# Hadamard weight transform moved beside self-attention, and feature attention reordered, in a four-layer decoder

**Trace summary.** One profiled execution on the slowest core, in us unless ns is written; L12 is line 12 of the kernel. 1 busy time (PEld: TensorE's weight loads), 2 busy tenths in 40 slices (PEclk: granted clock), 3 DMA queues, 4 the chain that ended last, 5 costly groups with the idle time before them and its releaser, 6 DMA issues. The chain is left out here.

```text
span 2774.0 us, 44376 instructions
## 1 busy us (share of the span) xinstructions
PE 2365.3 (85%) x16006; PEld 1263.1 (46%) x16006; DVE 1698.1 (61%) x2455; ACT 1173.9 (42%) x2466; POOL 1304.1 (47%) x726
## 2 busy tenths in 40 slices
PE   2787999996998989799998698899899997662778
PEld 2453444453555556244444454455344444331444
DVE  5656666644666767766562665867766652559665
ACT  2345454553443433354544343433345453332343
POOL 4340788882000544388877000454588885033310
PEclk9977999997999989799999799989799998785779
DMA  3011000001221011000000121011000000201011
GB/s 68 16 50 58 1 2 1 1 1 43 60 61 52 1 56 54 1 2 1 1 1 1 56 62 37 17 54 40 1 1 1 2 1 17 65 17 22 15 33 48
DMA packets 70414, 71.09 MB, mean 26 GB/s; under 512 B 34134, under 2 KB 51634, under 8 KB 69782
## 3 DMA queue, kind: packets, MB, share of 16 engines
q1 hardware_dynamic: 70238, 68.73, 8.5%
HBM read 65.86 MB, written 2.69 MB: 25 GB/s over the span
## 5 line engine op out<-in xcount | busy, mean ns | idle before, releaser
L1136 POOL TENSOR_TENSOR L_xattn_total_w<-L_xattn_total_w,L_xattn_pr 128x800 f32<-128x800 f32 x432 | 812.6, 1881 | 64.1 <-POOL L_xattn_total_w L1136 1.7
L1262 ACT ACTIVATE L_xattn_pr<-banks 128x400 f32<-128x400 f32 x1056 | 475.0, 501 | 470.9 <-PE banks L1185 435.8
L1290 DVE TENSOR_REDUCE L_xattn_top<-banks 128x4 f32<-128x1928 f32 x210 | 442.2, 2106 | 354.3 <-PE banks L1149 354.3
L1196 PE MATMUL banks<-L_xattn_pr,kv_tok 128*64 128x400 f32 x2112 | 446.0, 500 | 0.1
L1185 PE MATMUL banks<-L_xattn_q_hh,kv_hl 128*64 128x400 f16 x2304 | 396.8, 339 | 0.0
L1185 PE MATMUL banks<-L_xattn_q_l,kv_h 128*64 128x400 f16 x2304 | 390.8, 334 | 0.0
L1185 PEld LDWEIGHTS banks<-L_xattn_q_hh,kv_hl 128*64 128x64 f16 x2304 | 128.8, 107 | 264.8 <-ACT L_xattn_pr L1262 162.6
L401 POOL MEMSET L_attn_v<- 100x4096 f32 x3 | 10.5, 3516 | 496.5 <-POOLq L120 496.5
L1133 POOL TENSOR_TENSOR L_xattn_total_w<-L_xattn_pr 128x800 f32<-128x800 f32 x48 | 90.3, 1881 | 260.1 <-ACT L_xattn_pr L1262 259.9
L1546 PE MATMUL banks<-L_ffn_src_h,L_ffn_gu_h 128*128 128x400 f16 x584 | 197.0, 337 | 14.4 <-DVE L_ffn_src_l L1695 14.4
L1313 DVE RECIPROCAL banks<-banks 128x100 f32<-128x100 f32 x192 | 134.4, 749 | 108.5 <-PE banks L1210 108.5
(11 more groups left out here) (266 smaller groups left out, 4313.1 us busy)
## 6 DMA issues: line engine op xcount, KB each, us to landing
L_ffn_gu<-in_L_ffn_gu SPq DMA_DIRECT2D x73, 256.0 KB, 2.6
L_xattn_raw<-in_L_xattn_raw SPq DMA_DIRECT2D x32, 384.0 KB, 2.9
L_ffn_dn<-in_L_ffn_dn SPq DMA_DIRECT2D x65, 128.0 KB, 2.0
L_xattn_raw<-in_L_xattn_raw SPq DMA_DIRECT2D x16, 288.0 KB, 2.7
L_xattn_rkr<-in_L_xattn_rkr SPq DMA_DIRECT2D x48, 64.0 KB, 2.8
ctx_raw<-in_ctx SPq DMA_DIRECT2D x8, 352.0 KB
L_xattn_kct<-in_L_xattn_kct SPq DMA_DIRECT2D x16, 96.0 KB, 2.7
L_attn_wo<-in_L_attn_wo SPq DMA_DIRECT2D x4, 256.0 KB, 3.9
```

The lines of the kernel that those rows point to most:

```text
L1136: ins = pool.tensor_tensor(to, to, weights_of(u), ALU.add)
L1196: ins = pe.matmul(k.banks[DL * c:DL * (c + 1), PV, 0:NT], k.kv_tok[:, b, t, :], weights[:, c * NT:(c + 1) * NT], start=t == 0, stop=t == L ...
L1262: act.activation(weights_of(u)[0:m, c * NT:(c + 1) * NT], k.banks[0:m, c, 0:NT], ACT.Exp)\
L1290: dve.tensor_reduce(top3[:, 4 * p:4 * p + n], k.banks[:, TOPS:TOPS + n, 0:TOP], X, ALU.max)\
```

**Old kernel.**

| what | value |
|---|---|
| median of 3 runs (lowest to highest) | 2773.75 us (2772.58 to 2784.45) |
| profiled execution, its own time | 2775.82 us |
| its span | 2774.0 us |
| busy: PE / DVE / ACT / POOL | 85% / 61% / 42% / 47% |
| the three butterfly levels on VectorE, 128x1024 each | 6 operations of 1.23 us |
| self-attention of layer 2, normalize of units 2 to 13 on GpSimd | start at 1751.58 us, ..., 1786.19 us |
| feature attention, distance of batches 1, 2 and 3 on VectorE | start at 2518.94, 2524.98 and 2531.01 us |
| the last phase of feature attention on VectorE | ends at 2509.84 us |
| last addition to x in feature attention | 2571.05 us, lasting 0.42 us |

**Reference program.**

```python
# layer 2, self-attention: 16 heads of 16, causal, biases
q, k, v = heads(n @ wq.T + bq), heads(n @ wk.T + bk), heads(n @ wv.T + bv)
x = x + (softmax(q @ k.T * 0.25 + causal) @ v) @ wo.T + bo
# layer 2, cross attention over 1444 context rows (not touched)
# layer 2, feed forward with normalized Hadamard transforms H
h = H(n * SU_ug)
u, g = (h @ W_up.T) * Wscale_u, (h @ W_gate.T) * Wscale_g
x = x + H(H(silu(g) * u * SU_dp) @ W_down.T) * Wscale_dp
# the kernel applies the 1024-wide H and SU_dp to W_down instead of to the activations
# layer 3, feature attention: 16 query heads, 8 key/value heads, 8 angles each
q, k, v = heads(n @ Wq.T + bq), heads(n @ Wk.T + bk), heads(n @ Wv.T + bv)
feats(z) = [sin(p), cos(p)] / 4, where p = rope(z) / max(|z|, 1e-6) @ R.T
x = x + attend(feats(q), feats(k), v) @ Wo.T + bo
# attend: per token, 16 x 8 similarities between heads, times the 8 value heads
```

**Patch.** The block of the weight transform is gone. A class issues its loads with those of layer 2's self-attention, puts its eight matmuls on TensorE between the key projections and the value projections, four copies on ScalarE before the first exponentials, and gives GpSimd one half of a butterfly level after each normalize of units 2 to 7 and the product with the signs after that of unit 8. The store follows in the same block. In feature attention one more projection goes ahead of the first turn, rounding is one instruction instead of two, the bias is added to x per batch after the differences instead of at once before them, the distance of batch b+1 is taken before batch b is weighted, and the scaling of the similarities moves from VectorE to ScalarE.

```diff
 # self_attention: TensorE
                 project_qk(3)
+                if beside:
+                    beside.transform(pe)
                 pe.wait_ge(sem["wv"], 16)
                 pe.wait_ge(sem["proj_qk"], 2)
                 project_v(0)
                 project_v(1)
+                if beside:
+                    beside.freed(pe)
                 scores(0)
 # ScalarE
                 for m in range(4):
                     keep_qk(m)
+                if beside:
+                    beside.keep(act)
                 exponentials(0)
 # GpSimd
                     if u + AHEAD < UNITS:
                         stage(u + AHEAD)
                     normalize(u)
+                    if beside and u >= 2:
+                        beside.level(pool, u - 2)
...
+class HadamardWeights:
...
+    def transform(self, pe):
+        pe.wait_ge(self.s["loaded"], 48)
+        for m in range(FFN_TILES):
+            ins = pe.matmul(self.k.banks[:, m // 2, (m % 2) * D:(m % 2 + 1) * D], self.h128[:, :], self.wd[:, m, :],
+                            start=True, stop=True)
+            if m % 2:
+                ins.then_inc(self.s["turned"], 1)
+    def freed(self, pe):
+        pe.wait_ge(self.s["copied"], 4)
+    def keep(self, act):
+        for n in range(4):
+            act.wait_ge(self.s["turned"], n + 1)
+            act.activation(self.z[0][:, 2 * n:2 * n + 2, :].rearrange("p m d -> p (m d)"), self.k.banks[:, n, :], ACT.Copy,
+                           scale=1.0 / 32).then_inc(self.s["copied"], 1)
+    def level(self, pool, n):
+        s, z = self.s, self.z
+        if n == 0:
+            pool.wait_ge(s["copied"], 4)
+        if 1 <= n <= 6:
+            pool.wait_ge(s["step"], n)
+        if n < 6:
+            level = n // 2
+            src, dst = (t[:, :, :].rearrange("p (a two b) d -> p a two (b d)", two=2, b=1 << level)
+                        for t in (z[level % 2], z[(level + 1) % 2]))
+            pool.tensor_tensor(dst[:, :, n % 2], src[:, :, 0], src[:, :, 1], ALU.subtract if n % 2 else ALU.add)\
+                .then_inc(s["step"], 1)
+        elif n == 6:
+            pool.tensor_tensor(z[0][:, :, :], z[1][:, :, :], self.su[:, :].unsqueeze(2).broadcast_to((P, FFN_TILES, D)),
+                               ALU.mult).then_inc(s["step"], 1)
...
 # feature_attention: TensorE
                 project(0)
+                project(1)
                 for b in range(B):
-                    if b + 1 < B:
-                        project(b + 1)
+                    if b + 2 < B:
+                        project(b + 2)
                     turn(b)
                     angles(b)
 # ScalarE
+                waves(0)
                 for b in range(B + 3):
                     if b < B:
-                        waves(b)
+                        similarities(b)
+                    if b + 1 < B:
+                        waves(b + 1)
 # GpSimd
-                pool.tensor_tensor(k.x[:, :, :], k.x[:, :, :], bo[:, :].unsqueeze(1).broadcast_to((S, B, D)), ALU.add)\
-                    .then_inc(s["added_bias"], 1)
+                differences(0)
                 for b in range(B):
-                    differences(b)
+                    if b + 1 < B:
+                        differences(b + 1)
+                    add_bias(b)
 # VectorE
-                    dve.tensor_scalar(rnd[:, at], ph[:, at], MAGIC, None, ALU.add).then_inc(s["rounded"], 1)
-                    dve.wait_ge(s["rounded"], 2 * n + 1)
-                    dve.tensor_scalar(rnd[:, at], rnd[:, at], MAGIC, None, ALU.subtract).then_inc(s["rounded"], 1)
+                    dve.tensor_scalar(rnd[:, at], ph[:, at], MAGIC, MAGIC, ALU.add, ALU.subtract).then_inc(s["rounded"], 1)
...
-                dve.wait_ge(s["added_bias"], 1)
+                distances(0)
                 for b in range(B + 3):
+                    if b + 1 < B:
+                        distances(b + 1)
                     if b < B:
                         attend(b)
```

More of the change, by code:

```diff
@@ L175, with self_attention @@
 AHEAD = 3
-def self_attention(k, name, src, chunks, rows, scale, bias):
+def self_attention(k, name, src, chunks, rows, scale, bias, beside=None):
     nc, a = k.nc, k.a
@@ L222, in loads, with _ @@
                     sp.dma_start(dst[:, :], a[f"{name}_{nm}"].partition_broadcast(S)).then_inc(sem["bias"], 16)
+            if beside:
+                beside.loads(sp)
         layer_norm(k, loads)
         with nc.Block() as block:
+            @block.sync
+            def _(sp):
+                if beside:
+                    beside.store(sp)
             @block.tensor
@@ L1708 @@
 FFN_TILES = 8
[L1711 to L1754, removed]
@@ new lines, with __init__, sb, loads @@
+class HadamardWeights:
+    def __init__(self, k, ctx, name, down):
+        def sb(nm, shape):
+            return ctx.enter_context(k.nc.sbuf_tensor(f"{name}_{nm}", shape, F32))
+        self.k, self.name, self.down = k, name, down
+        self.wd = sb("wd", [P, FFN_TILES, D])
+        self.z = [sb(f"z{j}", [P, FFN_TILES, D]) for j in range(2)]
+        self.h128, self.su = sb("h128", [P, P]), sb("su", [P, FFN_TILES])
+        self.s = k.sems("hadamard", ("loaded", "turned", "copied", "step", "stored"))
+    def loads(self, sp):
+        a, s = self.k.a, self.s
+        sp.dma_start(self.wd[:, :, :], a[f"{self.name}_wd"]).then_inc(s["loaded"], 16)
+        sp.dma_start(self.h128[:, :], a["h256"][0:P, 0:P]).then_inc(s["loaded"], 16)
+        sp.dma_start(self.su[:, :], a[f"{self.name}_su_dp"]).then_inc(s["loaded"], 16)
+    def transform(self, pe):
[27 more added lines that the diff above has]
+                               ALU.mult).then_inc(s["step"], 1)
+    def store(self, sp):
+        sp.wait_ge(self.s["step"], 7)
+        sp.dma_start(self.down.rearrange("m p d -> p m d"), self.z[0][:, :, :]).then_inc(self.s["stored"], 16)
+        sp.wait_ge(self.s["stored"], 16)
@@ L1837, in feature_attention @@
         apart, wave = sb("apart", [S, 2, H * HKV, FE]), sb("wave", [S, 2, H * HKV, FE])
-        dots, m2 = sb("dots", [S, H, HKV]), sb("m2", [S, H * HD, HKV])
+        dots, m2 = sb("dots", [S, 2, H, HKV]), sb("m2", [S, H * HD, HKV])
         o = sb("o", [S, 2, H, HD])
@@ L1950, in waves, with similarities @@
                     act.activation(wave[:, b % 2], wave[:, b % 2], ACT.Square).then_inc(s["sine_squared"], 1)
+                def similarities(b):
+                    act.wait_ge(s["distance"], b + 1)
+                    act.activation(dots[:, b % 2], dots[:, b % 2], ACT.Copy, scale=-2.0 / 8, bias=FE / 8)\
+                       .then_inc(s["dotted"], 1)
                 def copy_back(b):
@@ L1997, in differences, with add_bias @@
                         .then_inc(s["apart"], 1)
+                def add_bias(b):
+                    pool.tensor_tensor(k.x[:, b, :], k.x[:, b, :], bo[:, :], ALU.add).then_inc(s["added_bias"], 1)
                 for b in range(B):
                     rotate(b)
-                pool.tensor_tensor(k.x[:, :, :], k.x[:, :, :], bo[:, :].unsqueeze(1).broadcast_to((S, B, D)), ALU.add)\
-                    .then_inc(s["added_bias"], 1)
+                differences(0)
                 for b in range(B):
-                    differences(b)
+                    if b + 1 < B:
+                        differences(b + 1)
+                    add_bias(b)
             @block.vector
@@ L2034, in phases, with distances @@
                     dve.wait_ge(s["phased"], last)
-                    dve.tensor_scalar(rnd[:, at], ph[:, at], MAGIC, None, ALU.add).then_inc(s["rounded"], 1)
-                    dve.wait_ge(s["rounded"], 2 * n + 1)
-                    dve.tensor_scalar(rnd[:, at], rnd[:, at], MAGIC, None, ALU.subtract).then_inc(s["rounded"], 1)
-                    dve.wait_ge(s["rounded"], 2 * n + 2)
+                    dve.tensor_scalar(rnd[:, at], ph[:, at], MAGIC, MAGIC, ALU.add, ALU.subtract).then_inc(s["rounded"], 1)
+                    dve.wait_ge(s["rounded"], n + 1)
                     dve.tensor_tensor(ph[:, at], ph[:, at], rnd[:, at], ALU.subtract).then_inc(s["wrapped"], 1)
-                def attend(b):
[L2042 to L2046, removed]
+                def distances(b):
+                    dve.wait_ge(s["sine_squared"], b + 1)
+                    if b >= 2:
+                        dve.wait_ge(s["weighted"], b - 1)
+                    dve.tensor_reduce(dots[:, b % 2].rearrange("s h g -> s (h g)"), wave[:, b % 2], X, ALU.add)\
+                       .then_inc(s["distance"], 1)
+                def attend(b):
                     dve.wait_ge(s["dotted"], b + 1)
+                    if b >= 1:
+                        dve.wait_ge(s["summed"], b)
                     dve.tensor_tensor(m2[:, :, :].rearrange("s (h d) g -> s h d g", h=H),
-                                      dots[:, :, :].unsqueeze(2).broadcast_to((S, H, HD, HKV)),
+                                      dots[:, b % 2].unsqueeze(2).broadcast_to((S, H, HD, HKV)),
```

(11 more changed lines are left out.)

**After the run.** Run time went down by 1.1%.

| what | before | after |
|---|---|---|
| median (lowest to highest), 4 runs each | 2777.51 us (2772.58 to 2784.45) | 2746.08 us (2745.23 to 2749.70) |
| ratio, 95% interval | | 0.9888 (0.9861 to 0.9914) |
| profiled execution, its own time | 2775.82 us | 2749.70 us |
| its span | 2774.0 us | 2747.9 us |

A forecast was written before the change was run, and what follows sets the result against it. Stages run one after another, each summed by itself, with GpSimd becoming the limit in self-attention: 2773.75 - 28.6 + 16 - 8, given as about 2749, taken as 2751 us for longer waits; range 2742 to 2762.

The forecast's parts named there:

- The block of its own was worth 28.6 us: Between cross attention's last addition and the next layer norm: the transform's block lies wholly on the path; removing it gives 28.6 us.
- Self-attention loses 16 us: Layer 2's self-attention: GpSimd becomes the limit, about 12 us lost; matmuls and copies delay the start by about 4 more.
- Feature attention gains 8 us: Layer 3's feature attention: 3.0 + 2.8 + 1.5 + 1.8 - 1 gives about 8 us.
- The early projection saves only about 1.5 us, as TensorE's order of turn, angles and project binds.: Feature attention's first phase: TensorE's order still binds, so the earlier projection saves about 1.5 us, not a share of each batch.
- The operation on the norms falls from 3.30 to 0.3 us: Feature attention: the norm's small operation took 3.30 us while GpSimd added the bias, and should fall to some 0.3 us.
- One rounding pass of 2.78 us goes: Feature attention: one rounding pass of 2.78 us disappears, counted as 2.8 us in the sum.
- The second phase gains 1.8 us less 1: Feature attention: eight scalings of 0.23 us leave VectorE, which binds there; about 1 us is lost waiting for the second wave.
- The way to slower: Butterflies at 6 us add 22, feature attention gains nothing, weights' load holds TensorE 10 us: about 2791 us; slower 0.02.

**Why the forecast direction was right and one stage was undersized.**

The main cause of the 31 us (2777.51 to 2746.08, ratio 0.9888) is twofold, and the two halves are nearly equal. Moving the weights' transform took a block of 28.6 us off the path and gave 14.9 us back in self-attention; alone it made the kernel 15 us faster (ratio 0.9947). The new order of feature attention took 14.3 us off that stage, half of it (6.8 us) by the projection made one batch earlier; alone the new order made the kernel 14 us faster by the ratio of 0.9949, 12.6 us by the medians.

**The block of its own was worth 28.6 us: right.** The gap between the last addition of cross attention and the next norm went from 29.24 to 0.62 us, and with the block put back it was 29.25 us.

**Self-attention loses 16 us: right in mechanism, 14.9 measured.** It was said that GpSimd would set the pace, for 12 us, and the matmuls and copies delay the start, for 4. Units took 4.6 us instead of 3.15 while GpSimd had a butterfly half in them, with VectorE idle for up to 1.47 us at a time. With the seven GpSimd operations left out that stage was 11.4 us shorter and 3.5 us over the kernel before. The halves took 2.37 us each (estimated 2.3), the product with the signs 3.60 (estimated 4.5).

**Feature attention gains 8 us: the direction held, the size did not; 14.3 measured.** By its terms:

- *The early projection saves only about 1.5 us, as TensorE's order of turn, angles and project binds.* This is the step that failed. The part from the first bias to the last went from 26.83 to 19.87 us, 7.0 shorter. With the projection alone made late again, the stage was 6.8 us longer. That order does bind TensorE, but its cycle had 1.24 us of idle time in it, waiting for ScalarE's copy of the turned batch; and ScalarE first squared the next batch, whose projection had just been made. The kernel before, ScalarE (L1935 squares, L1941 the copy) and TensorE (L1896 the angles):

```profile
2480.05 0.52 ACT L1935 ACTIVATE L_attn_square<-L_attn_qk 100x384 f32<-100x384 f32 x1 [3.17 <-DVE L_attn_qk L2013]
2480.48 0.39 ACT L1941 COPY L_attn_qkT<-banks 128x300 f32<-128x300 f32 x1
...
2480.92 0.74 PE L1896 MATMUL banks<-L_attn_rb,L_attn_qkT 128*100 128x64 f32 x6 [1.24 <-ACT L_attn_qkT L1941]
```

Swapping these two on ScalarE, with the projection still late, took the stage from 120.4 to 117.0 us. So a cycle that runs through an engine's sequence was taken as that engine's work, without asking what the wait inside it hung on. The remaining 3.4 us are the third projection made during the wait for the first rotation (2.8) and TensorE's waits for rotations (0.9), less 0.3 at the end of the stage.
- *The operation on the norms falls from 3.30 to 0.3 us: right.* It took 0.26. With the bias of x added in one piece again it took 3.32 and ended 0.12 us behind GpSimd's operation.
- *One rounding pass of 2.78 us goes: it did, but 2.0 us came back beside it.* The subtraction after it took 3.39 us instead of 1.36. The pass that went had itself been lengthened: it ran beside GpSimd's first two differences, and the pass of the same shape just ahead of it took 1.41 us. In the changed kernel the subtraction stands beside those differences in its place. The kernel before, then the changed one:

```profile
2502.68 5.15 POOL L1994 TENSOR_TENSOR L_attn_apart<-L_attn_ph 100x1024 f32<-100x1024 f32 x2 [3.62 <-DVE L_attn_ph L2039]
2504.22 1.41 DVE L2035 TENSOR_SCALAR L_attn_rnd<-L_attn_ph 100x1152 f32<-100x1152 f32 x1
2508.48 1.36 DVE L2039 TENSOR_TENSOR L_attn_ph<-L_attn_ph,L_attn_rnd 100x1152 f32<-100x1152 f32 x1
```

```profile
2476.15 5.15 POOL L2034 TENSOR_TENSOR L_attn_apart<-L_attn_ph 100x1024 f32<-100x1024 f32 x2 [4.64 <-DVE L_attn_ph L2081]
2479.14 3.39 DVE L2081 TENSOR_TENSOR L_attn_ph<-L_attn_ph,L_attn_rnd 100x1152 f32<-100x1152 f32 x1
```

From the end of those differences to the end of the last phase it was 2.01 us before (2507.83 to 2509.84) and 1.23 after (2481.30 to 2482.53): the pass was worth 0.8 us, and the rest of its 2.78 was time beside GpSimd that passed to the next operation. A small pass of the first group went too (0.4 us).
- *The second phase gains 1.8 us less 1: 2.6 measured.* A batch got 0.38 us shorter (6.03 to 5.65), not 0.23: with the operation its waits on both sides went as well. Over the seven steps from batch to batch that is 2.7. In the first batch two things cancelled: VectorE idled 2.41 us for the second wave, and its first scaling and product, 1.33 and 4.33 us before beside GpSimd's differences, became one product of 3.34.

The Trainium skill, "SBUF — State Buffer", section "Who interferes with whom", says that a VectorE operation in one of the modes that use two ports contends with GpSimd, and that whichever of them issues first blocks the other for its whole instruction; and that a VectorE operation with two inputs in SBUF contends with a GpSimd operation that reads SBUF. The trace agrees: the operation on the norms ended 0.12 us behind GpSimd's, and the subtraction, which has two inputs, ended 1.2 us after GpSimd's two differences (2482.53 and 2481.30), about its own length of 1.36 us with GpSimd idle.

**The sum was wrong as written.** 2773.75 - 28.6 + 16 - 8 is 2753, not about 2749 as the text had it, and the 2751 forecast then went a little above the wrong figure. The forecast change was 23 us by that number and 21 by its terms; the measured one was 31. The terms missed 6.3 us in feature attention and overcharged self-attention by 1.1. Another 2.2 us came from two stages with unchanged code, cross attention (1.2) and the feed forward (1.0), at which the forecast had put nothing; they recur in the experiments' profiles. The forecast also started from 2773.75 us for the kernel before, and the measured change of 31 us from 2777.51; from the former it is 28. The measured 2746.08 us lies within the stated range, but the mechanism of the largest miss, the early projection, was wrong.

**The way to slower did not come about.** It needed butterfly operations of 6 us beside VectorE, a hold by the load of 10 us, and no gain in feature attention. They took 2.37 us each, the matmuls began right behind the key projections, and that stage gained 14.3 us.

**What to carry to other kernels.**

When an engine's own order seems to bind, look at the idle time inside its cycle and follow it through the queue of the engine that ends it: an operation may be waiting behind one that needs the newest data. Work put into another engine's gaps costs only what exceeds those gaps: here 17.8 us of GpSimd operations cost 11.4, and a private block of 28.6 us went. Before pricing an operation that is to go, look at what runs beside it: a rounding pass of 2.78 us was mostly time beside GpSimd's differences, 2.0 us of which passed to the next VectorE operation when the pass was gone.

**What the runs showed of the hardware that was not expected.**

The sublayer behind feature attention has the same code in all kernels, but took 82.5 to 83.0 us in five profiles (the kernel before, and the changed kernel with the transform's block put back, with the late projection, without the butterflies, and with the bias of x in one piece), 85.0 us with only the transform moved, and 87.5 or 87.6 us in the changed kernel and with the late projection and ScalarE's copy ahead of the squares. The windows view gives for a stretch its length, the busy time of TensorE, its weight loads, VectorE, ScalarE and GpSimd, and then TensorE's granted clock, the DMA share and GB/s; the clock is the third figure from the end. First the kernel before, from 8 us and from 72 us after that norm's table load:

```profile
2585.50:2593.50 8.00, 7.19 (x20) 4.05 (x20) 1.07 (x4) 2.78 (x9) 3.52 (x1) 0.64 0.00 0
2649.50:2657.50 8.00, 6.34 (x95) 4.13 (x95) 4.52 (x8) 4.19 (x8) 4.39 (x3) 1.00 0.01 2
```

and the changed kernel in the same places of its stage:

```profile
2555.70:2563.70 8.00, 7.20 (x17) 3.68 (x16) 1.16 (x4) 2.34 (x7) 3.52 (x1) 0.50 0.00 0
2619.70:2627.70 8.00, 6.35 (x68) 4.03 (x72) 6.11 (x11) 3.79 (x7) 4.53 (x3) 0.89 0.00 1
```

TensorE was busy for 8.4 of the 24 us ahead of the first window in both kernels, at a granted clock of 0.50. In the changed kernel it stayed at the lower level of 1.2 GHz through that whole window (0.50), and in the kernel before it reached 2.4 GHz within it (0.64). Towards the end of the sublayer the clock fell once more in the changed kernel, 0.89 against 1.00. With only the transform moved the first window had 0.50 too and the later one 1.00, and the sublayer took 85.0 us, so each of the two differences goes with 2 to 3 us. Together they go with the 4.5 us by which this sublayer was longer in the profile of the changed kernel, and which hide as much of the gain in this pair of profiles. Whether the new order makes the longer case likelier is open: six profiles of experiments carry parts of the change, one of them took 87.6 us and one 85.0. The other three timed executions of the changed kernel had spans of 2743.5 to 2744.7 us against 2747.9 for the profiled one, which would fit a clock that rises in time, but they have no trace.

The Trainium skill, "TensorE: Matmul & The Clock Gate", section "Part 1: The HAM clock gate", says that the moment at which the clock rises differs from run to run of the same kernel. The rows above agree in so far as it differs between executions of this sublayer, whose own code is the same; the code ahead of it is not.
